# Head of an eight-core graph-attention kernel: first weight in three chunks, second group's moments and load reordered, warm-up spread between the first transposes

## The chip, the cores and the metric

The kernel runs on one Trainium2 chip, on all 8 of its cores, 16 graphs on each. There is no traffic between the cores. The metric is the device time of the slowest core, in microseconds (us).

## The reference

The input is x, 128 graphs of 128 nodes with 384 features, and an adjacency matrix for each graph. Two graph layers follow one another, each as x = x + layer(relu(layernorm(x))). The first layer (L0) is itself applied twice (l = 0, 1). Cut to what matters here:

```python
h = jnp.maximum(_layernorm(x, axis=-1), 0.0)
for l in range(2):                                   # L0
    m_left = jnp.einsum('bsh,oh->bso', h, W_left[l])
    m_right = jnp.einsum('bsh,oh->bso', h, W_right[l])
    u_left = jnp.einsum('bih,bjh->bij', h, m_left) / temper
    u_right = jnp.einsum('bih,bjh->bij', h, m_right) / temper
    u = u_left * adj_tri + u_left * diag_mask + u_right * jnp.swapaxes(adj_tri, 1, 2)
    delta_exp_u = jnp.exp(u) * adj
    attention = delta_exp_u / (jnp.sum(delta_exp_u, axis=2, keepdims=True) + 1e-10)
    h_lin = jnp.einsum('bsh,oh->bso', h, W_lin[l]) + b_lin[l]
    ctx = jnp.matmul(attention, h_lin)
    h = jax.nn.relu(_layer_norm(ctx, ln_a[l], ln_b[l]))
x = x + h
```

The second layer (L1) has the same pattern once more, with softmax scores h h^T, three weights and biases, and a diagonal term. All of it is in float32.

## The kernel before, in words

Each core takes its 16 graphs in four groups of four (G = 4). A tile of a group holds 128 nodes on the partitions, with 4 graphs and 384 features along the free axis; the 384 features make three chunks of 128 (KC = 3). Layer l = 0 of L0 is called set A, layer l = 1 set B. The order in which PE goes through the steps is written out in the list `order` (L165 to L183): for the first group that is turn (transposes of the normalized input), project (h times W_left and W_right), values (h times W_lin), scores, and then the turn of the second group. The other engines each have a program of their own that follows this order by hand, and the engines meet at semaphores.

Every float32 product is made of three products of rounded parts. A tensor is split into a high part (a cast to float32r on ACT) and a low part (the difference, on DVE), and PE computes high x high, high x low and low x high. `split_product` (L330) issues these three for each of the three chunks, so 9 products make one result. This holds for the weights too. A weight is loaded by SyncE's queue into a staging buffer that is borrowed from a tile not in use yet (L116), ACT makes the high part in `weights_high` (L488, L491), DVE the low part in `weights_low` (L659, L662). Six weights belong to L0: 0, 1 and 2 are W_left, W_right and W_lin of set A, 3, 4 and 5 those of set B, which are first used after the first context. Each is 576 KB and is split as one 128x1152 tile.

The head of the program, which is the part around the change, goes as follows.

- **SyncE** issues the loads of the first four graphs one by one (L245), the weights 0 to 2 (L236), the adjacency of the first group (adj_tr and adj_n, L232, L233), the bias, and then waits until PE has done the first transposes (L251), since the load of the second group's x (L229) overwrites the same tile xin. Weights 3 to 5 and the three layer-norm constants follow. In later groups it loads adjacency and x by the same queue.
- **DVE** takes the moments of each of the four graphs (L716, L719), centres and scales it (L724), makes the low part of weight 0, the low parts of the transposed input (`turned_low`, L605), those of weights 1 and 2, and then, between the low parts of the projections (`pt_low`, L617), the moments of the second group (`front(1)`, L582 and L587), the low part of weight 3 and the centring of the second group (`centre`, L594). Each `pt_low` gives a PSUM bank free.
- **GpSimd** makes the inverse standard deviations (L860, L862), then the masks of the first group from the adjacency (L852, L853), then the second group's inverse.
- **ACT** casts weights 0 and 1, then applies relu to the transposed input into its high part (`turned`, L427), casts weight 2, and goes on with the casts of the projections (`pt_high`, L439), with weights 3, 4 and 5 between them.
- **PE** first runs 20 transposes of the identity (`keep_warm`, L397), whose result nobody reads. The first turn (L318) goes graph by graph, as each is centred. Then come 20 more such transposes, and then the first projection: six results j = 0 to 5, of which 0 to 2 use weight 0 and 3 to 5 weight 1 (L222). They go to three PSUM banks in turn, so j needs `pt_low` of j - 3. Before the scores PE waits for the low parts of the last three (L371 to L373).

Of the kernel before, what the change touches and what calls it, by code (L numbers as in the profile page):

```python
# [35 lines left out]
A, B = 0, 1  # L36
WARM_UP = 20
LN_EPS = 1e-5
# [12 lines left out]
def l0_phase(nc, kept, x, adj, adj_t, w_left, w_right, w_lin_t, b_lin, ln_cols, ln_a1, ln_b1, l1_consts, l1_weights, adj_diag, x2):  # L51
# [10 lines left out]
    with ExitStack() as ctx:  # L62
# [66 lines left out]
        consts_set = sem("consts_set")  # L129
        w_loaded, w_hi_ready, w_ready = sems("w_loaded", 9), sem("w_hi_ready"), sem("w_ready")  # L130
        l1_consts_loaded = sem("l1_consts_loaded")
# [75 lines left out]
        def norms(n, g):  # L207


            return g + (G if n == 2 else 1)  # L210

        def weight_hi(n):

            return w_hi[n // 3 % 2][n % 3][:]
# [12 lines left out]
        def _(sp):  # L227
# [7 lines left out]
            def load_weights(n, src):  # L235
                sp.dma_start(staging[n], src.rearrange("(k p) n -> p k n", p=P)).then_inc(w_loaded[n], 16)  # L236

# [8 lines left out]
            l0_weights = [w[s] for s in (A, B) for w in (w_left, w_right, w_lin_t)]  # L246
            for n in range(3):
                load_weights(n, l0_weights[n])
            load_adj(A, 0)
            sp.dma_start(bias[:], b_lin.partition_broadcast(P)).then_inc(bias_loaded, 16)  # L250
            wait_turned(A, 0)  # L251
            load_x(x_g[1])
            for n in range(3, 6):
# [4 lines left out]
            for t in range(1, groups):  # L258
# [26 lines left out]
                if t >= 2:  # L285

                    sp.wait_ge(x2_ready, t - 1)
                    sp.dma_start(x2_g[t - 2], xres[:]).then_inc(x2_stored, 16)

                    sp.wait_ge(x2_stored, 16 * (t - 1))  # L290
                else:

                    sp.wait_ge(w_ready, 6)
                sp.dma_start(xres[:], x_g[t - 1]).then_inc(xres_loaded, 16)
# [7 lines left out]
        def _(pe):  # L302
# [7 lines left out]
            def turn(s, g):  # L310
                src = (xin, c[A])[s]
                if (s, g) == (A, 0):

                    banks = [open_bank("ht", s, g, k) for k in range(KC)]
                    for i in range(G):
                        pe.wait_ge(z0_ready, i + 1)
                        for k, (bank, full) in enumerate(banks):
                            mm = pe.transpose(bank[:, i * S:(i + 1) * S], src[:, i, k * P:(k + 1) * P], ident[:])  # L318
                            if i == G - 1:
                                mm.then_inc(full, 1)  # L320
                    return

# [18 lines left out]
            def project(s, g, parts):  # L341
                def wait_split(k):

                    _, _, empty, use = bank_of("ht", s, g, k)
                    pe.wait_ge(*((empty, use) if s == A else (ht_lo_ready, KC * g + k + 1)))

                for j in parts:
                    m, w = split_of(s, g, j)
                    if g == 0:

                        pe.wait_ge(w_ready, 3 * s + w + 1)
                    bank, full = open_bank("pt", s, g, j)
                    cut = slice(m * P, (m + 1) * P)
                    split_product(bank[:], [
                        ((w_hi[s][w][:, k, cut], w_lo[s][w][:, k, cut]), (ht_hi[set_of(s, g)][:, k, :], ht_lo[set_of(s, g)][:, k, :]))
                        for k in range(KC)], wait_split if j == 0 else None).then_inc(full, 1)

            def values(s, g, graphs):
                if g == 0:

                    pe.wait_ge(w_ready, 3 * s + 3)
                for i in graphs:
# [40 lines left out]
            for step, s, g, parts in order:  # L403
                if (step, s, g) == ("project", A, 0):
                    keep_warm(WARM_UP)
                if step == "turn":
# [11 lines left out]
        def _(act):  # L418
# [69 lines left out]
            def weights_high(n):  # L488

                act.wait_ge(w_loaded[n], 16)  # L490
                act.copy(weight_hi(n), staging[n]).then_inc(w_hi_ready, 1)  # L491

            weights_high(0)
            weights_high(1)
            turned(A, 0)
            weights_high(2)
            pt_high(A, 0, ALL[:2])
            weights_high(3)
            pt_high(A, 0, ALL[2:3])
            weights_high(4)  # L500
            pt_high(A, 0, ALL[3:4])
            weights_high(5)
            pt_high(A, 0, ALL[4:])
            val_high(A, 0, (0,))
            turned(A, 1)
            exponential(A, 0)
# [68 lines left out]
        def _(dve):  # L575
# [83 lines left out]
            def weights_low(n):  # L659

                dve.wait_ge(w_hi_ready, n + 1)
                dve.tensor_tensor(weight_lo(n), staging[n], weight_hi(n).bitcast(F32), ALU.subtract).then_inc(w_ready, 1)  # L662

            def front(g):
# [79 lines left out]
            pt_low(A, 0, ALL[3:])  # L744

            dve.wait_ge(bias_loaded, 16)

            dve.wait_ge(w_ready, 1)
# [1078 lines left out]
```

## Time and profile before

| What | us |
|---|---|
| Time before, median of 3 runs | 361.63 |
| The three runs | 360.38, 361.63, 364.05 |
| Profiled execution, span of its slowest core (core 3) | 362.1 |
| Span of its fastest core (core 2) | 354.8 |
| PE busy on core 3 | 335.5 (93%) |
| DVE / ACT / GpSimd busy on core 3 | 270.8 / 168.9 / 207.4 |

A time is that of the slowest of the eight cores. A span goes from the first to the last instruction of a core. The profiled execution has no other time than its spans; that of its slowest core stands 0.5 us above the median and between the three runs. Busy time of PE says only that products are in flight. In rows, a column "idle before <-releaser" tells how long the engine was idle ahead of the instruction and what ended it. A transfer's time to landing counts from its issue.

### The profile page before, as it was taken

To read this page: it belongs to the slowest core of one execution; us is meant where nothing else is said; L and a number is where in the kernel's file an instruction comes from. 1 tells how busy PE (TensorE), PEld (TensorE's weight loads), DVE (VectorE), ACT (ScalarE), POOL (GpSimd) and SP (SyncE) were. 2 spreads that over 40 slices of the span, in tenths; PEclk is the share of its full clock that TensorE was granted. 3 is DMA by queue.
4 is the path that set the end of the run, shared out by engine and by line. 5 is a ranking of instruction groups with operands and counts; after the bars stand their busy time and mean duration, and the time that the engine had idled before them with its cause. 6 is when DMAs were issued, how large, how long until landed. Compare 5 with 4: busy or idle time off the path is not lost. (4 is left out here: it accounts for less than half of the span.)

```text
span 362.1 us, 5203 instructions; the slowest of 8 cores (354.8 to 362.1 us)
## 1 busy us (share of the span) xinstructions
PE 335.5 (93%) x1880; PEld 310.5 (86%) x1880; DVE 270.8 (75%) x570; ACT 168.9 (47%) x327; POOL 207.4 (57%) x216
## 2 busy tenths in 40 slices
PE   5959999999999999999999899889999999996980
PEld 4747988989989989989989889889989999995970
DVE  4636575675664788764868875939999889999987
ACT  1515345545536535528462767356606706606220
POOL 4021373250580494654577352647948998977984
PEclk9896999999999999999999999989999999999695
DMA  7980062010080000056200371031082010430213
GB/s 169 275 242 27 1 188 104 3 58 0 6 243 10 1 0 2 0 166 212 67 1 0 81 226 59 0 116 31 13 261 105 1 31 0 142 122 0 89 65 110
DMA packets 26538, 29.19 MB, mean 81 GB/s; under 512 B 1296, under 2 KB 26256, under 8 KB 26512
## 3 DMA queue, kind: packets, MB, share of 16 engines
q1 hardware_dynamic: 26368, 28.65, 25.7%
q8 instruction: 15, 0.25, 0.3%
q10 hardware_dynamic: 144, 0.20, 0.1%
q14 instruction: 11, 0.09, 0.1%
HBM read 23.34 MB, written 5.51 MB: 80 GB/s over the span
## 5 line engine op out<-in xcount | busy, mean ns | idle before, releaser
L879 POOL TENSOR_TENSOR val_lo<-val,val_hi 128x384 fp32r<-128x384 f32 x31 | 31.3, 1015 | 49.2 <-ACT val_hi L446 48.9
L617 DVE TENSOR_TENSOR pt_lo<-pp,pt_hi 128x512 fp32r<-128x512 f32 x48 | 32.5, 684 | 30.0 <-ACT pt_hi L439 30.0
L439 ACT CAST pt_hi<-pp 128x512 fp32r<-128x512 f32 x48 | 28.1, 586 | 51.4 <-PE pp L338 51.4
L1190 PE MATMUL l_pq<-kept_w_hi,ht_split 128*128 128x384 f32 x144 | 50.2, 348 | 0.1
L1191 PE MATMUL l_pq<-kept_w_lo,ht_split 128*128 128x384 f32 x144 | 49.4, 343 | 0.0
L1192 PE MATMUL l_pq<-kept_w_hi,ht_split 128*128 128x384 f32 x144 | 49.4, 343 | 0.0
L1657 POOL TENSOR_TENSOR l_val_lo<-l_val,l_val_hi 128x384 fp32r<-128x384 f32 x32 | 33.1, 1058 | 5.1 <-ACT l_val_hi L1267 5.1
L446 ACT CAST val_hi<-val 128x384 fp32r<-128x384 f32 x32 | 16.1, 514 | 32.5 <-DVE val L630 32.2
L1190 PEld LDWEIGHTS l_pq<-kept_w_hi,ht_split 128*128 128x128 f32 x144 | 28.1, 195 | 0.6 <-DVE l_val L1360 0.6
L1191 PEld LDWEIGHTS l_pq<-kept_w_lo,ht_split 128*128 128x128 f32 x144 | 28.0, 195 | 0.0
L1192 PEld LDWEIGHTS l_pq<-kept_w_hi,ht_split 128*128 128x128 f32 x144 | 27.8, 193 | 0.0
L852 POOL TENSOR_TENSOR m_right<-adj_n,after 128x512 f32<-128x512 f32 x8 | 10.8, 1355 | 25.2 <-DMA adj_n<-in_adj 25.2
L887 POOL TENSOR_TENSOR eu<-um 128x512 f32<-128x512 f32 x7 | 9.0, 1289 | 27.1 <-DVE um L642 27.1
L630 DVE TENSOR_TENSOR val<-pq,bias 128x384 f32<-128x384 f32 x32 | 17.1, 551 | 9.2 <-PE pq L338 9.2
L336 PE MATMUL pp<-ht_hi_a,kept_w_hi 128*128 128x512 f32 x54 | 21.3, 394 | 0.0
L338 PE MATMUL pp<-ht_hi_a,kept_w_lo 128*128 128x512 f32 x54 | 21.3, 394 | 0.0
L337 PE MATMUL pp<-ht_lo_a,kept_w_hi 128*128 128x512 f32 x54 | 21.3, 394 | 0.0
L337 PE MATMUL pp<-ht_split,w_hi 128*128 128x512 f32 x54 | 21.1, 390 | 0.0
L338 PE MATMUL pp<-ht_split,w_lo 128*128 128x512 f32 x54 | 21.1, 390 | 0.0
L1267 ACT CAST l_val_hi<-l_val 128x384 fp32r<-128x384 f32 x32 | 14.8, 509 | 13.4 <-DVE l_val L1360 13.4
L336 PE MATMUL pp<-ht_split,w_hi 128*128 128x512 f32 x54 | 21.0, 389 | 0.0
L1360 DVE TENSOR_TENSOR l_val<-l_pq,l_bias 128x384 f32<-128x384 f32 x32 | 16.3, 543 | 5.1 <-PE l_pq L1192 5.1
(232 smaller groups left out, 1057.6 us busy)
## 6 DMA issues: line engine op xcount, KB each, us to landing
xres<-in_x SPq DMA_DIRECT2D x4, 768.0 KB, 5.1
xin<-x_scratch SPq DMA_DIRECT2D x4, 768.0 KB, 5.3
xin<-in_x SPq DMA_DIRECT2D x3, 768.0 KB, 8.8
x_scratch<-xres SPq DMA_DIRECT2D x3, 768.0 KB, 3.7
adj_tr<-in_adj_t SPq DMA_DIRECT2D x8, 256.0 KB, 4.7
adj_n<-in_adj SPq DMA_DIRECT2D x8, 256.0 KB, 4.7
l_xres<-x_scratch SPq DMA_DIRECT2D x2, 768.0 KB, 6.3
out<-l_xres SPq DMA_DIRECT2D x2, 768.0 KB, 3.5
```

The source lines that it names most:

```text
L336: pe.matmul(out, l_hi, r_hi, start=(n == 0), stop=False)
L337: pe.matmul(out, l_hi, r_lo, start=False, stop=False)
L338: mm = pe.matmul(out, l_lo, r_hi, start=False, stop=(n == last))
L439: act.copy(pt_hi[:, m, w, :], bank[:]).then_inc(pt_hi_ready[s], 1)
L617: dve.tensor_tensor(pt_lo[:, m, w, :], bank[:], pt_hi[:, m, w, :].bitcast(F32), ALU.subtract).then_inc(empty, 1)
L630: dve.tensor_tensor(val[:, i, :], bank[:, 0:H], bias[:, s, :], ALU.add).then_inc(empty, 1)
L879: pool.tensor_tensor(val_lo[:, i, 0:H], val[:, i, :], val_hi[:, i, 0:H].bitcast(F32), ALU.subtract).then_inc(val_lo_ready[s], 1)
L1190: pe.matmul(out_ap, l_hi, r_hi, start=(n == 0), stop=False)
L1191: pe.matmul(out_ap, l_hi, r_lo, start=False, stop=False)
L1192: mm = pe.matmul(out_ap, l_lo, r_hi, start=False, stop=(n == last))
L1360: dve.tensor_tensor(out_buf[:, i, 0:H], bank[:, 0:H], bias[:, w, :], ALU.add).then_inc(empty, 1)
L1657: pool.tensor_tensor(val_lo[w][:, i, 0:H], val[w][:, i, :], val_hi[w][:, i, 0:H].bitcast(F32), ALU.subtract).then_inc(val_lo_ready, 1)
```

## The change

It touches the head of the L0 phase only. Its parts:

1. Weight 0 is loaded, cast and split into its low part in three chunks of 192 KB (128x384) rather than at once. The first projection (j = 0) waits chunk by chunk. The counts of the semaphore w_ready rise by two (`weights_done`), and weights 6 to 8 share semaphores with 3 to 5 (`loaded_of`).
2. SyncE's queue: the load of the second group's x moves ahead of the first group's adjacency and the bias, and weights 3 to 5 wait until that load has landed.
3. ACT: weight 1's cast comes after the high parts of the transposed input, weight 2's after two casts of the projection, and weights 3 to 5 after the first value cast, ahead of the second group's turned.
4. DVE: the second group's moments come after `pt_low` of j = 3 rather than of j = 0, its centring after that of j = 4; weight 3's low part moves behind the first masked scores.
5. PE: 32 warm-up transposes at the start rather than 20, then 6, 3, 3 and 9 behind the first turn's four graphs rather than 20 ahead of the projection (53 rather than 40 in all).

```diff
-WARM_UP = 20
+WARM_UP = 32
+WARM_BETWEEN = (6, 3, 3, 9)
...
+        def loaded_of(n):
+            return (w_loaded[n - 1], 16) if n < 6 else (w_loaded[n - 4], 32)
+        def weights_done(n):
+            return n + KC
...
             l0_weights = [w[s] for s in (A, B) for w in (w_left, w_right, w_lin_t)]
-            for n in range(3):
+            for k in range(KC):
+                sp.dma_start(staging[0][:, k, :], l0_weights[0][k * P:(k + 1) * P, :]).then_inc(first_loaded[k], 16)
+            for n in range(1, 3):
                 load_weights(n, l0_weights[n])
+            wait_turned(A, 0)
+            load_x(x_g[1])
             load_adj(A, 0)
             sp.dma_start(bias[:], b_lin.partition_broadcast(P)).then_inc(bias_loaded, 16)
-            wait_turned(A, 0)
-            load_x(x_g[1])
+            sp.wait_ge(x_loaded, 16)
             for n in range(3, 6):
                 load_weights(n, l0_weights[n])
...
                                 mm.then_inc(full, 1)
+                        keep_warm(WARM_BETWEEN[i])
...
+                def wait_first(k):
+                    pe.wait_ge(w_ready, k + 1)
+                    wait_split(k)
...
-                if (step, s, g) == ("project", A, 0):
-                    keep_warm(WARM_UP)
...
-            weights_high(0)
+            for k in range(KC):
+                act.wait_ge(first_loaded[k], 16)
+                act.copy(weight_hi(0)[:, k, :], staging[0][:, k, :]).then_inc(w_hi_ready, 1)
+            turned(A, 0)
             weights_high(1)
-            turned(A, 0)
+            pt_high(A, 0, ALL[:2])
             weights_high(2)
-            pt_high(A, 0, ALL[:2])
-            weights_high(3)
-            pt_high(A, 0, ALL[2:3])
-            weights_high(4)
-            pt_high(A, 0, ALL[3:4])
-            weights_high(5)
-            pt_high(A, 0, ALL[4:])
+            pt_high(A, 0, ALL[2:])
             val_high(A, 0, (0,))
+            for n in range(3, 6):
+                weights_high(n)
             turned(A, 1)
...
-            weights_low(0)
-            turned_low(A, 0)
+            first_weights_low(0)
+            first_weights_low(1)
+            turned_low(A, 0, (0,))
+            first_weights_low(2)
+            turned_low(A, 0, (1, 2))
             weights_low(1)
+            pt_low(A, 0, ALL[:2])
             weights_low(2)
-            pt_low(A, 0, ALL[:1])
+            pt_low(A, 0, ALL[2:4])
             front(1)
-            pt_low(A, 0, ALL[1:2])
-            weights_low(3)
-            pt_low(A, 0, ALL[2:3])
+            pt_low(A, 0, ALL[4:5])
             centre(2, 1, xin, z_ready[A])
-            pt_low(A, 0, ALL[3:])
+            pt_low(A, 0, ALL[5:])
...
             masked(A, 0)
+            weights_low(3)
             turned_low(A, 1)
```

## Rows read from the trace of the kernel before

**Rows 1.** Spans and granted clock of the cores: the fastest and the slowest

```profile
core 2: 354.8 us, clock 0.978
core 3: 362.1 us, clock 0.961
```

**Rows 2.** Timeline, PE: first score product on core 2, then on core 3

```profile
29.10 0.36 PE L336 MATMUL pq<-pt_hi,ht_split 128*128 128x256 f32 x1
...
36.10 0.35 PE L336 MATMUL pq<-pt_hi,ht_split 128*128 128x256 f32 x1
```

**Rows 3.** Timeline of core 3, 17 to 36 us: start, duration, engine, operation

```profile
17.27 0.59 ACT L439 CAST pt_hi<-pp 128x512 fp32r<-128x512 f32 x1 [1.24 <-PE pp L338]
...
18.38 0.68 DVE L617 TENSOR_TENSOR pt_lo<-pp,pt_hi 128x512 fp32r<-128x512 f32 x1
...
24.50 1.94 DVE L582 BATCH_NORM_STATS2 stats<-xin 128x6 f32<-128x384 f32 x4 [5.44 <-DMA xin<-in_x]
...
27.22 1.02 POOL L862 TENSOR_TENSOR inv_in<-inv_in,num 128x4 f32<-128x4 f32 x1
...
27.58 0.77 PE L336 MATMUL pp<-ht_split,kept_w_hi 128*128 128x512 f32 x1 [4.05 <-DVE pt_lo L617]
...
29.32 1.64 DVE L594 TENSOR_SCALAR xin<-xin,mv_in,inv_in 128x384 f32<-128x384 f32 x4
...
34.45 0.34 PE L336 MATMUL pq<-kept_w_hi,ht_split 128*128 128x384 f32 x1
```

**Rows 4.** Timeline of core 3, 9 to 18 us: the same columns

```profile
9.76 0.48 DVE L724 TENSOR_SCALAR xin<-xin,mv_in,inv_in 128x384 f32<-128x384 f32 x1 [0.44 <-POOL inv_in L862]
9.97 1.15 ACT L491 CAST kept_w_hi<-val 128x1152 fp32r<-128x1152 f32 x1 [7.89 <-DMA val<-in_l_w_left]
...
11.16 1.36 DVE L662 TENSOR_TENSOR kept_w_lo<-val,kept_w_hi 128x1152 fp32r<-128x1152 f32 x1 [0.93 <-ACT kept_w_hi L491]
...
12.36 1.16 ACT L491 CAST kept_w_hi<-c 128x1152 fp32r<-128x1152 f32 x1 [1.23 <-DMA c<-in_l_w_right]
...
14.04 1.89 DVE L605 SCALAR_TENSOR_TENSOR ht_split<-pp,ht_split 128x512 fp32r<-128x512 f32 x3 [1.52 <-ACT ht_split L427]
...
14.87 1.17 ACT L491 CAST kept_w_hi<-xres 128x1152 fp32r<-128x1152 f32 x1
14.88 0.47 PE L336 MATMUL pp<-ht_split,kept_w_hi 128*128 128x512 f32 x1 [0.65 <-DVE ht_split L605]
...
15.66 0.40 PE L336 MATMUL pp<-ht_split,kept_w_hi 128*128 128x512 f32 x1
...
17.77 0.39 PE L336 MATMUL pp<-ht_split,kept_w_hi 128*128 128x512 f32 x1
```

**Rows 5.** Transfers issued by core 3, first 40 us: KB each, us from issue to landing

```profile
bias<-in_l_b_lin SPq DMA_DIRECT2D x1, 384.0 KB, 14.0
```

**Rows 6.** Timeline, GpSimd: the first masks on core 3

```profile
17.91 1.71 POOL L852 TENSOR_TENSOR m_right<-adj_n,after 128x512 f32<-128x512 f32 x1 [8.19 <-DMA adj_n<-in_adj]
...
19.57 0.64 POOL L853 TENSOR_SCALAR_AFFINE_SELECT m_left<-adj_tr 128x512 f32<-128x512 f32 x1
```

**Rows 7.** Timeline, GpSimd: the second mask on core 4

```profile
17.66 1.76 POOL L853 TENSOR_SCALAR_AFFINE_SELECT m_left<-adj_tr 128x512 f32<-128x512 f32 x1
```

**Rows 8.** Timeline, PE: the first warm-up on core 3, then on core 2

```profile
1.59 4.53 PE L397 MATMUL pq<-ident 128*128 128x128 f32 x20 [1.59 <-POOL ident L839]
...
1.59 3.78 PE L397 MATMUL pq<-ident 128*128 128x128 f32 x20 [1.59 <-POOL ident L839]
```

**Rows 9.** Timeline of core 3: last low part, first context product

```profile
47.45 0.84 DVE L647 TENSOR_TENSOR eu_lo<-eu,eu_hi 128x512 fp32r<-128x512 f32 x1 [0.30 <-ACT eu_hi L456]
...
52.66 0.34 PE L336 MATMUL pq<-val_hi,eu_hi 128*128 128x386 f32 x1
```

**Rows 10.** Timeline, PE, core 5: the product behind its stall

```profile
25.89 0.48 PE L336 MATMUL pp<-ht_split,kept_w_hi 128*128 128x512 f32 x1 [1.98 <-DVE pt_lo L617]
```

**Rows 11.** Stretches of core 5: busy time by engine, then clock, DMA share, GB/s

```profile
27.00:30.50 3.50, 3.50 (x10) 2.65 (x9) 3.50 (x7) 3.32 (x5) 0.00 (x0) 0.53 0.28 101
```

More of the change, by code:

```diff
@@ L129, in l0_phase @@
         consts_set = sem("consts_set")
-        w_loaded, w_hi_ready, w_ready = sems("w_loaded", 9), sem("w_hi_ready"), sem("w_ready")
+        w_loaded, w_hi_ready, w_ready = sems("w_loaded", 5), sem("w_hi_ready"), sem("w_ready")
+        first_loaded = sems("first_loaded", KC)
         l1_consts_loaded = sem("l1_consts_loaded")
@@ L235, in load_weights @@
             def load_weights(n, src):
-                sp.dma_start(staging[n], src.rearrange("(k p) n -> p k n", p=P)).then_inc(w_loaded[n], 16)
+                sp.dma_start(staging[n], src.rearrange("(k p) n -> p k n", p=P)).then_inc(loaded_of(n)[0], 16)
             def wait_turned(s, g):
@@ L291, in _ @@
                 else:
-                    sp.wait_ge(w_ready, 6)
+                    sp.wait_ge(w_ready, weights_done(5))
                 sp.dma_start(xres[:], x_g[t - 1]).then_inc(xres_loaded, 16)
@@ L345, in wait_split @@
                     pe.wait_ge(*((empty, use) if s == A else (ht_lo_ready, KC * g + k + 1)))
+                def wait_first(k):
+                    pe.wait_ge(w_ready, k + 1)
+                    wait_split(k)
                 for j in parts:
                     m, w = split_of(s, g, j)
-                    if g == 0:
-                        pe.wait_ge(w_ready, 3 * s + w + 1)
+                    if g == 0 and 3 * s + w > 0:
+                        pe.wait_ge(w_ready, weights_done(3 * s + w))
                     bank, full = open_bank("pt", s, g, j)
@@ L355, in project @@
                         ((w_hi[s][w][:, k, cut], w_lo[s][w][:, k, cut]), (ht_hi[set_of(s, g)][:, k, :], ht_lo[set_of(s, g)][:, k, :]))
-                        for k in range(KC)], wait_split if j == 0 else None).then_inc(full, 1)
+                        for k in range(KC)], (wait_first if (s, g) == (A, 0) else wait_split) if j == 0 else None).then_inc(full, 1)
             def values(s, g, graphs):
                 if g == 0:
-                    pe.wait_ge(w_ready, 3 * s + 3)
+                    pe.wait_ge(w_ready, weights_done(3 * s + 2))
                 for i in graphs:
@@ L488, in weights_high @@
             def weights_high(n):
-                act.wait_ge(w_loaded[n], 16)
+                act.wait_ge(*loaded_of(n))
                 act.copy(weight_hi(n), staging[n]).then_inc(w_hi_ready, 1)
-            weights_high(0)
+            for k in range(KC):
+                act.wait_ge(first_loaded[k], 16)
+                act.copy(weight_hi(0)[:, k, :], staging[0][:, k, :]).then_inc(w_hi_ready, 1)
+            turned(A, 0)
             weights_high(1)
-            turned(A, 0)
+            pt_high(A, 0, ALL[:2])
             weights_high(2)
-            pt_high(A, 0, ALL[:2])
-            weights_high(3)
-            pt_high(A, 0, ALL[2:3])
-            weights_high(4)
-            pt_high(A, 0, ALL[3:4])
-            weights_high(5)
-            pt_high(A, 0, ALL[4:])
+            pt_high(A, 0, ALL[2:])
             val_high(A, 0, (0,))
+            for n in range(3, 6):
+                weights_high(n)
             turned(A, 1)
@@ L659, in weights_low, with first_weights_low @@
             def weights_low(n):
-                dve.wait_ge(w_hi_ready, n + 1)
+                dve.wait_ge(w_hi_ready, weights_done(n))
                 dve.tensor_tensor(weight_lo(n), staging[n], weight_hi(n).bitcast(F32), ALU.subtract).then_inc(w_ready, 1)
+            def first_weights_low(k):
+                dve.wait_ge(w_hi_ready, k + 1)
+                dve.tensor_tensor(weight_lo(0)[:, k, :], staging[0][:, k, :], weight_hi(0)[:, k, :].bitcast(F32),
+                                  ALU.subtract).then_inc(w_ready, 1)
             def front(g):
@@ L733, in _ @@
                 first_centre(i)
-            weights_low(0)
-            turned_low(A, 0)
+            first_weights_low(0)
[3 more added lines that the diff above has]
+            turned_low(A, 0, (1, 2))
             weights_low(1)
+            pt_low(A, 0, ALL[:2])
             weights_low(2)
-            pt_low(A, 0, ALL[:1])
+            pt_low(A, 0, ALL[2:4])
             front(1)
-            pt_low(A, 0, ALL[1:2])
-            weights_low(3)
-            pt_low(A, 0, ALL[2:3])
+            pt_low(A, 0, ALL[4:5])
             centre(2, 1, xin, z_ready[A])
-            pt_low(A, 0, ALL[3:])
+            pt_low(A, 0, ALL[5:])
             dve.wait_ge(bias_loaded, 16)
-            dve.wait_ge(w_ready, 1)
+            dve.wait_ge(w_ready, KC)
             values_out(A, 0, (0,))
             masked(A, 0)
+            weights_low(3)
             turned_low(A, 1)
```

## Prediction

> **What bounds the kernel now.** I read the spans of the cores first, then a timeline of PE on every core, then the head of the slowest core engine by engine, then its transfers and its clock. The spans go from 354.8 us on core 2 to 362.1 on core 3 [rows 1]. The reader is to see that this spread of 7.3 is made before 40 us. The first score product starts at 29.10 on core 2 and at 36.10 on core 3 [rows 2]; from there to the end core 2 takes 354.8 - 29.1 = 325.7 and core 3 326.0. I made the same subtraction on the other six cores, and all eight lie between 325.6 and 326.0. So what follows the first scores is a block of constant length, PE is busy nearly all through it, and the time of a core is the start of its first scores plus 325.9. The change touches only what comes ahead, so the question is where that start goes on the slowest core.
>
> On core 3 the head has three losses. The projection starts at 14.88, although the last graph was centred at 10.24 [rows 4]: ACT first casts weight 0 (9.97) and weight 1, which it gets at 12.36, and only behind that (13.52) comes the relu of the transposed input, whose first low part starts at 14.04. Second, after four of the six results PE stands for 4.05 us [rows 3]: it needs the bank that DVE frees, and DVE sits in the second group's moments, 5.44 us idle until x lands at 24.50. Third, the clock then falls: the last two results, 18 products, take from 27.58 to 34.45, 6.87 us, where nine take 17.77 - 15.66 = 2.11 at the full clock [rows 3, 4], so 2.65 are lost to the 1.2 GHz level. Core 2 has neither stall nor fall there, which is why it ends first.
>
> **The change part by part, on core 3.** Chunks of weight 0. Cast and low part are the same work in three pieces, 1.15/3 = 0.39 and 1.36/3 = 0.46 each [rows 4]; two more instructions on either engine cost an estimated 0.05 each. All of weight 0 is there at 9.97, so ACT is done with it by 10.4, and the relu no longer waits for weight 1. The last transposes start right behind 10.24; a first relu takes about 0.5 (13.52 to 14.04), so the first high part is ready near 11.2. DVE: two chunk low parts 10.25 to 11.2, low part of turned chunk 0 (1.89/3 = 0.63) to 11.85, third weight chunk to 12.3, the two other turned chunks to 13.55. PE starts at 11.9, its second and third triples (0.70 each) wait for DVE, and result 0 is complete at 13.6 + 0.7 + 0.1 = 14.4, against 14.88 + 2.19 = 17.07 before. That gains 2.7. Bounds: 3.0 if only the first triple waits, 1.6 if PE or ACT are a whole microsecond later than this.
>
> Results 1 to 5. Weight 1's cast now stands behind the relu, from 12.4 to 13.5, its low part is ready at 15.0, and result 3 needs it at 18.6: hidden by 3.6. Weight 2, landed at 14.87, is cast behind two casts of results (17.4 to 18.5), and its low part is ready at 19.9 where values need it at 25: hidden. Bank 0 is freed near 16, bank 1 near 18.1, bank 2 near 20.6, each ahead of need. So PE runs 14.4 + 5 x 2.11 = 24.95 and values, nine products in 1.6 (34.45 to 36.10 [rows 2, 3]), to 26.55, and the stall of 4.05 and the low clock behind it are gone.
>
> What is late next. Result 3 ends at 20.75; its cast (0.59) and low part (0.68) [rows 3] bring DVE to 22.3. Then come the moments, which need x. Before, x landed 4.2 after the bias (issued at 6.3, + 14.0 = 20.3 [rows 5]; 24.50 - 20.3). Now it follows weight 2, issued once the transposes are done near 11, while the queue still holds weight 2 until 14.87. So I take 14.9 + 4.2 = 19.1; as low bound 18, as high bound 24.5, its place of before. At 19.1 it is hidden by 3 us. From the first statistic to GpSimd's inverse takes 28.24 - 24.50 = 3.74, so 26.0; centring 1.64 to 27.65; the low part of result 5, put behind it, 0.68 to 28.3; scores start at 28.4. PE thus waits 1.8 where it had no such wait. That gives back a part of the gain: 36.1 - 28.4 = 7.7 net, where without this wait it would be 9.5.
>
> GpSimd. The second group's inverse stands behind the first masks, and their adjacency is moved behind x. adj_n landed at 17.91, 3.0 after weight 2; now 19.1 + 3.0 = 22.1. The masks took 1.71 + 0.64 = 2.35 [rows 6], so they end at 24.45, 0.2 ahead of the moments (24.65). With 1.76 for the second mask, as on core 4 [rows 7], they end at 25.6 and cost 0.9. I take the lower value, since on core 3 the second mask of 0.64 ran while DVE was idle, and in the new place DVE does statistics or PSUM work. The Trainium skill (GPSIMD Engine Reference, Specifications) says that GpSimd shares its SBUF interfaces with VectorE and that the two get in each other's way when VectorE has two SBUF inputs. By that rule the masks end at 24.45, as moments read one; had weight 3's low part stayed there, it would be 25.6.
>
> Weights 3 to 5. They wait for x (19.1) and then stand behind adjacency and bias, which fill the queue until about 24.5; the bytes up to weight 5 are the same, so it should land near 30. ACT casts the three behind the first value cast (29.7), 3 x 1.15 to 33.3. The second turn starts at 28.4 + 4.3 = 32.7, so this costs turned at most 0.3, and weight 3's low part costs DVE 1.36 ahead of turned_low. Both are covered: the first context starts at 52.66 and its last input is ready at 48.29 [rows 9], 4.4 of slack; if that cover were gone, 1.4 would be the price.
>
> Warm-up. Twenty transposes took 4.53 on core 3 and 3.78 on core 2 [rows 8], so 0.23 each at the low level, and an estimated half of that once the clock is up. Thirty-two end between 7.4 and 8.9, the first graph is centred at 7.7. With 6, 3 and 3 between the graphs PE reaches the last graph at 10.2 to 10.8 where it is ready at 10.24. I charge 0.3. Bounds: 0 and 1.0, a clock that comes up as late as a core can have it.
>
> Sum: 362.1 - 7.7 + 0.3 = 354.7. The other cores follow the same chain from their own last centring (9.1 to 10.3), so all eight end between 353 and 355. The span of 362.1 is the profiled execution's time; the median shown is 361.6, and I leave the 0.5 between them out, as the three runs spread by 3.7.
>
> **The rivals.**
> - The clock falls in the new wait. Core 5 stood 1.98 us, and soon after ran a stretch of 3.5 us at 0.53 [rows 10, 11], price half of it, 1.7. Three cores with shorter stalls kept their clock. My wait of 1.8 is close to core 5's, and one core of eight suffices: 356.4.
> - The masks become the bound. If adj_n lands at 23.5 and the masks take 1.71 + 1.76, they end at 27.0, 2.3 behind the moments: 357.0. For it speaks that GpSimd's order was not changed with the queue's; against it the 3.0 us between weight 2 and adj_n.
> - Transposes don't raise the clock. Then 32 + 12 spare and 12 true ones at 0.23 run from 1.59 to 14.3, the last turn is 3.7 later than here, and the time is 358.4. Rows 8 speak against it: core 2's twenty were faster than core 3's at equal work. The Trainium skill (TensorE: Matmul & The Clock Gate, Part 4: PE-mode transpose) says that the full rate does not engage for transposes; by it this rival would hold, and the trace disagrees with its 3.78.
> - Slower than before: x lands no earlier (24.5), as core 3's transfers are held up by others and not by their order. Scores then start at 24.5 + 3.74 + 1.64 + 0.68 + 0.1 = 30.7, and weights 3 to 5, now issued only at 24.5, land 14.0 later as the bias did, with 2.4 more for each further one (weight 0 to weight 1: 9.97 to 12.36), the last at 43.3. Its cast, turned and turned_low (1.15 + 1.6 + 0.6) end at 46.7; the second group's projection, before at 52.66 - 6.3 = 46.3, could start at 45.3 but PE would have been there at 40.9, 4.4 idle, and pay 2.65 of low clock: 362.1 - 1.0 + 2.65 = 363.7. It decides once weight 5 lands behind some 43. Against it: the queue was full from 2 to 24 us and served in order, weights 0, 1, 2 and adj_n landing 2.4 to 3.0 apart.
> - Better than forecast: x's centring is not what the scores wait for, by a shorter DVE chain; PE's own work then sets 26.6, that is 352.8.
>
> **How the numbers follow.** Forecast 0.55, clock 0.20, masks 0.10, better 0.08, transposes 0.04, slower 0.03. The likeliest gives 354.7. The range leaves out the last three but their edges: 353.0 to 357.5. About 1% (3.6 us) can be told from no change here. Faster by more than that, below 358.0, are forecast, clock, masks and better, 0.93, less 0.01 for two of them at once: 0.92. The transposes' rival and that 0.01 give 0.05 within 1%, and 0.03 are left for slower.
>
> **What would show it.** Right: the first scores of all cores between 27 and 29 and 325.9 from there; the projection's first product near 12; no PE wait on a result's low part before the scores, and one of 1 to 2 us there, ended by DVE; x landing near 19 with DVE not waiting on it; masks ending near 24.5; spans of the cores within 2 us of each other. Wrong: DVE idle on x, GpSimd busy with masks when the moments are done, a granted clock near 0.5 behind the scores' wait, or ACT waiting for weights 3 to 5 with PE idle ahead of the second projection.

## The result, and the profile after

The changed kernel takes 356.9 us (median of four runs, 356.8 to 357.1). The kernel before had 362.6, now with a fourth run beside the three known ahead of the prediction. The ratio is 0.985, with a 95% interval from 0.982 to 0.989, so the change is faster by 1.5%. Some executions of any of these kernels run in a slower state, in which the cores of a die show a lower clock; all times given here leave those out. The forecast was 354.7 with a range of 353.0 to 357.5: the time is inside, near its upper end, and the gain of 5.7 us is smaller than the 7.4 that the prediction had against the profiled execution.

The spans of the cores, which went from 354.8 to 362.1 [rows 1], now lie within 1.8 us. The slowest is core 5:

```profile
core 0: 353.7 us, clock 0.982
...
core 5: 355.4 us, clock 0.981
core 6: 353.6 us, clock 0.983
```

Runs come with the span of each core besides their time. The time is always 1.7 to 1.9 above the span of the slowest core, in this kernel, in the one before and in every experiment. The profiled execution of before thus had a time near 363.9, at the top of its runs, and not 0.5 above the median, as I had put it.

The timeline of core 5, which answers to [rows 4] and [rows 3] (start, duration, engine, line; idle before and its releaser in brackets; other rows left out):

```profile
8.34 0.52 ACT L515 CAST kept_w_hi<-val 128x384 fp32r<-128x384 f32 x1 [6.25 <-DMA val<-in_l_w_left]
...
9.84 1.00 ACT L515 CAST kept_w_hi<-val 128x384 fp32r<-128x384 f32 x2 [0.99 <-DMA val<-in_l_w_left]
...
9.91 0.48 DVE L749 TENSOR_SCALAR xin<-xin,mv_in,inv_in 128x384 f32<-128x384 f32 x1 [0.44 <-POOL inv_in L890]
...
10.31 1.02 DVE L686 TENSOR_TENSOR kept_w_lo<-val,kept_w_hi 128x384 fp32r<-128x384 f32 x2
...
10.81 1.58 ACT L446 ACTIVATE ht_split<-pp 128x512 fp32r<-128x512 f32 x3
...
11.45 0.69 DVE L624 SCALAR_TENSOR_TENSOR ht_split<-pp,ht_split 128x512 fp32r<-128x512 f32 x1
...
12.52 1.28 DVE L624 SCALAR_TENSOR_TENSOR ht_split<-pp,ht_split 128x512 fp32r<-128x512 f32 x2
...
15.03 0.59 ACT L458 CAST pt_hi<-pp 128x512 fp32r<-128x512 f32 x1 [1.59 <-PE pp L354]
...
22.55 1.93 DVE L601 BATCH_NORM_STATS2 stats<-xin 128x6 f32<-128x384 f32 x4
```

The projection's first product on this core (timeline, PE):

```profile
12.28 0.47 PE L352 MATMUL pp<-ht_split,kept_w_hi 128*128 128x512 f32 x1 [0.30 <-DVE ht_split L624]
```

On the eight cores it starts at 11.5 to 12.7, where core 3 had 14.88 [rows 4]. The first chunk of weight 0 is cast at 8.34, before all graphs are centred (10.39). The relu starts at 10.81 and no longer stands behind weight 1. The cast of result 0 is at 15.03, where it was at 17.27 [rows 3]. The second group's moments start at 22.55 without a bracket: DVE does not wait for x, which lands 6.8 us after its issue at 11.03, at 17.8.

Then the place where PE now waits (timeline of core 5, PE, first score product; then DVE behind the inverse):

```profile
28.70 0.36 PE L352 MATMUL pq<-pt_hi,ht_split 128*128 128x256 f32 x1 [1.63 <-DVE pt_lo L636]
```

```profile
26.31 1.65 DVE L613 TENSOR_SCALAR xin<-xin,mv_in,inv_in 128x384 f32<-128x384 f32 x4 [0.84 <-POOL inv_in L890]
27.88 0.68 DVE L636 TENSOR_TENSOR pt_lo<-pp,pt_hi 128x512 fp32r<-128x512 f32 x1
```

The old stall of 4.05 us is gone; in its place is one of 1.63 ahead of the scores, because the low part of result 5 stands behind the centring. All eight cores show it, 1.63 to 1.65 long. The first scores start at 27.98 to 29.16, where they started at 29.10 to 36.10 [rows 2].

GpSimd on core 5 (timeline), which answers to [rows 6]: the masks end at 23.7, and the bracket of the next row shows that GpSimd then waits 1.32 for DVE's moments. So the masks hold nothing up. (DVE does wait 0.84 for the inverse that GpSimd makes from these moments, as the bracket of the centring above shows.)

```profile
21.77 1.29 POOL L880 TENSOR_TENSOR m_right<-adj_n,after 128x512 f32<-128x512 f32 x1 [11.90 <-DMA adj_n<-in_adj]
23.02 0.64 POOL L881 TENSOR_SCALAR_AFFINE_SELECT m_left<-adj_tr 128x512 f32<-128x512 f32 x1
24.98 0.20 POOL L888 TENSOR_TENSOR inv_in<-mv_in,num 128x4 f32<-128x4 f32 x1 [1.32 <-DVE mv_in L606]
```

Last, what follows the first scores. It was 325.6 to 326.0 on all cores. It is now 325.6 to 325.9 on five of them, but 326.1, 326.2 and 326.7 on cores 1, 7 and 5. In the second layer GpSimd waits on four cores (1, 2, 5 and 7) for the first adjacency, by 0.27 to 0.45, which it did nowhere before. On core 5 this ends in a fall of the clock (timeline of GpSimd and PE, then PE's stretch with its busy time, clock, DMA share and GB/s):

```profile
237.11 1.22 POOL L1692 TENSOR_SCALAR_AFFINE_SELECT l_m_lr<-l_adj_tr 128x512 f32<-128x512 f32 x2 [0.45 <-DMA l_adj_tr<-in_adj_t]
...
243.97 0.44 PE L1218 MATMUL l_pq<-kept_w_hi,ht_split 128*128 128x384 f32 x1 [1.78 <-DVE l_val L1388]
```

```profile
244.50:248.50 4.00, 4.00 (x16) 0.57 0.00 0
```

PE has a pause at this place on other cores too, 1.30 long on the four where GpSimd did not wait. On core 5 it is 1.78, and the clock falls behind it; on core 1 it is 1.73, and the clock stays at 1.00.

### The profile page after: what moved, and what is told of

Read it like the earlier page. It is cut to its first block and busy times, and to the rows that moved or that the text cites. A ratio compares the mean times of both kernels' runs of the same rounds, so it can differ in the third digit from the quotient of the medians.

```text
span 355.4 us, 5235 instructions; the slowest of 8 cores (353.6 to 355.4 us)
## 1 busy us (share of the span) xinstructions
PE 330.3 (93%) x1893; PEld 306.2 (86%) x1893; DVE 270.6 (76%) x572; ACT 169.1 (48%) x329; POOL 209.3 (59%) x216
## 5 line engine op out<-in xcount | busy, mean ns | idle before, releaser
L907 POOL TENSOR_TENSOR val_lo<-val,val_hi 128x384 fp32r<-128x384 f32 x31 | 31.3, 1015 | 41.1 <-ACT val_hi L465 40.6
L636 DVE TENSOR_TENSOR pt_lo<-pp,pt_hi 128x512 fp32r<-128x512 f32 x48 | 32.5, 684 | 29.4 <-ACT pt_hi L458 29.4
L880 POOL TENSOR_TENSOR m_right<-adj_n,after 128x512 f32<-128x512 f32 x8 | 10.9, 1359 | 36.1 <-DMA adj_n<-in_adj 36.1
L465 ACT CAST val_hi<-val 128x384 fp32r<-128x384 f32 x32 | 16.1, 514 | 32.7 <-DVE val L649 32.5
L1218 PEld LDWEIGHTS l_pq<-kept_w_hi,ht_split 128*128 128x128 f32 x144 | 27.5, 191 | 3.1 <-DVE l_val L1388 3.1
L1220 PEld LDWEIGHTS l_pq<-kept_w_hi,ht_split 128*128 128x128 f32 x144 | 27.6, 192 | 0.0
L915 POOL TENSOR_TENSOR eu<-um 128x512 f32<-128x512 f32 x7 | 10.0, 1432 | 27.5 <-DVE um L661 27.5
```

Of the source, the lines that this page charges most:

```text
L636: dve.tensor_tensor(pt_lo[:, m, w, :], bank[:], pt_hi[:, m, w, :].bitcast(F32), ALU.subtract).then_inc(empty, 1)
L907: pool.tensor_tensor(val_lo[:, i, 0:H], val[:, i, :], val_hi[:, i, 0:H].bitcast(F32), ALU.subtract).then_inc(val_lo_ready[s], 1)
L1218: pe.matmul(out_ap, l_hi, r_hi, start=(n == 0), stop=False)
L1220: mm = pe.matmul(out_ap, l_lo, r_hi, start=False, stop=(n == last))
```

## The experiments

Each was timed in four to eleven runs beside the kernel before on the same chip, whose median there was 362.4 to 362.7. Times are medians. The table gives, worked out from the profiled execution of each, the start of the first scores (mean of the eight cores, and the latest) and the range of the block behind it. The block behind is the time from a core's first scores to its end. These two are to be read first, as a time alone mixes them.

| Kernel | time | first scores, mean / latest | block behind |
|---|---|---|---|
| before | 362.6 | 31.8 / 36.1 | 325.6 to 326.0 |
| changed | 356.9 | 28.5 / 29.2 | 325.6 to 326.7 |
| centring last | 355.7 | 26.5 / 26.9 | 325.6 to 326.9 |
| old load order | 359.1 | 28.7 / 29.8 | 325.6 to 328.7 |
| moments early | 355.9 | 27.2 / 27.9 | 325.7 to 326.8 |
| reordering alone | 359.4 | 30.5 / 31.3 | 325.6 to 327.2 |
| whole weight | 359.8 | 30.2 / 31.8 | 325.6 to 327.3 |
| whole load, chunks | 358.6 | 29.3 / 31.1 | 325.6 to 326.3 |
| old warm-up | 359.1 | 30.0 / 30.6 | 325.7 to 328.1 |
| no warm-up after the start | 359.6 | 30.3 / 31.2 | 326.1 to 328.2 |
| centring last, adjacency first | 354.9 | 26.8 / 27.4 | 325.6 to 326.0 |
| before, adjacency first | 363.5 | 32.0 / 33.2 | 325.6 to 326.0 |
| changed, adjacency first | 356.3 | 28.5 / 29.0 | 325.5 to 325.9 |
| all three | 355.8 | 27.1 / 28.0 | 325.5 to 326.0 |

**Centring last.** The wait ahead of the scores was put down to the order on DVE. One edit tests this.

```diff
-            pt_low(A, 0, ALL[4:5])
+            pt_low(A, 0, ALL[4:])
             centre(2, 1, xin, z_ready[A])
-            pt_low(A, 0, ALL[5:])
```

> The changed kernel with one edit: the second group's centring stands behind the low part of result 5 instead of ahead of it. Changed kernel: time 356.9, scores wait 1.6 on every core. If the centring is what the scores wait for, the wait goes to under 0.2, first scores start near 26.5 to 27.5, the second turn's input is ready ahead of need (centred near 28.5, turn near 31), and the time is 1.6 lower, 355.3. Rival, that another late wait (second turn, or masks) takes its place: the time is within 0.5 of 356.9 and PE waits at the second turn.

Measured: 355.7, ratio 0.981 (0.978 to 0.984). The wait is gone on all cores (core 7, PE, values and first score product; no bracket is left) and scores start at 26.1 to 26.9:

```profile
26.02 0.34 PE L354 MATMUL pq<-kept_w_hi,ht_split 128*128 128x384 f32 x1
26.29 0.35 PE L352 MATMUL pq<-pt_hi,ht_split 128*128 128x256 f32 x1
```

The scores are somewhat earlier than the 26.5 to 27.5 expected, but the time fell by 1.2, not 1.6, as the block behind grew, to 326.7 to 326.9 on five cores. Core 7 shows the place, in the second layer (GpSimd's timeline):

```profile
235.43 1.22 POOL L1691 TENSOR_SCALAR_AFFINE_SELECT l_m_lr<-l_adj_tr 128x512 f32<-128x512 f32 x2 [1.19 <-DMA l_adj_tr<-in_adj_t]
```

**The old load order.**

```diff
-            wait_turned(A, 0)
-            load_x(x_g[1])
             load_adj(A, 0)
             sp.dma_start(bias[:], b_lin.partition_broadcast(P)).then_inc(bias_loaded, 16)
-            sp.wait_ge(x_loaded, 16)
+            wait_turned(A, 0)
+            load_x(x_g[1])
```

> The changed kernel with only the order of SyncE's queue as before: adjacency and bias ahead of the second group's x. If the load order is worth what the prediction says, x lands at 20 to 24.5 instead of 18 to 19, DVE stands up to 2 us for it on the slowest cores (moments start at 22.6 now), scores start up to 2 us later there, and a fall of the clock may add 1.7: time 358.5 to 360.5, spans of the cores spread by 2 to 4. Rival, that the later place of the moments alone suffices: time 356.9 within 0.5.

Measured: 359.1, so the order of the queue is worth 2.2. In the profiled execution DVE waits for x on only two cores, 0 and 7, and they are the slowest, at 356.8 and 358.1. DVE on core 7, then stretches of PE's work there (busy, clock, DMA share, GB/s):

```profile
23.25 1.94 DVE L599 BATCH_NORM_STATS2 stats<-xin 128x6 f32<-128x384 f32 x4 [1.36 <-DMA xin<-in_x]
```

```profile
20.00:26.00 6.00, 6.00 (x30) 1.00 0.98 264
26.00:29.40 3.40, 0.33 (x2) 0.88 0.29 105
29.40:36.00 6.60, 6.59 (x33) 0.54 0.00 1
```

DVE waits 1.36 for x, PE then stands 3.1 ahead of the scores rather than 1.6, and what follows runs at 0.54 of the full clock. Core 0, with a pause of 3.2, shows the same for a shorter time. So a transfer late by 1.4 costs this core 1.5 and, by the clock, a further 2.9: its block behind the first scores is 328.7.

**Moments early, x early.**

```diff
-            pt_low(A, 0, ALL[:2])
+            pt_low(A, 0, ALL[:1])
+            front(1)
+            pt_low(A, 0, ALL[1:2])
             weights_low(2)
-            pt_low(A, 0, ALL[2:4])
-            front(1)
-            pt_low(A, 0, ALL[4:5])
+            pt_low(A, 0, ALL[2:5])
```

> The changed kernel, but DVE takes the second group's moments behind the low part of result 0, as before, with weight 2's low part behind result 1's. If what counted was that x lands early, moments run at 18 to 20, result 4 waits at most 0.5, centring is done before result 5 and the wait ahead of the scores shrinks: time 355.5 to 357. If the place of the moments on DVE is what removed the old stall of up to 4 us, it comes back by 1.5 or more: time above 358.5.

Measured: 355.9, 1.1 faster than the changed kernel. With x early, the late place of the moments is thus not needed against the stall of before. The run with the old load order shows the other half: with x late but the moments behind result 3, no result waited for a bank either, and the late x showed ahead of the scores. So either step alone removes the stall among the results, and only the early x also removes its cost. With x there at 16 to 18, the early place is even the better one, since the centring is over sooner (the wait ahead of the scores is 0 to 0.6).

**The reordering alone, in the kernel before.** Loads, moments, low parts and ACT's weights 3 to 5 as in the change, but weight 0 whole, weight 1 cast ahead of turned, and the old warm-up:

```diff
+            wait_turned(A, 0)
+            load_x(x_g[1])
             load_adj(A, 0)
             sp.dma_start(bias[:], b_lin.partition_broadcast(P)).then_inc(bias_loaded, 16)
-            wait_turned(A, 0)
-            load_x(x_g[1])
+            sp.wait_ge(x_loaded, 16)
...
             weights_low(1)
+            pt_low(A, 0, ALL[:1])
             weights_low(2)
-            pt_low(A, 0, ALL[:1])
+            pt_low(A, 0, ALL[1:4])
             front(1)
...
```

> The kernel before with only the reordered load, moments, casts and low parts (no chunks, old warm-up, weight 1 cast ahead of turned). By the sum: result 0 still ends near 17 (18.4 where weight 1 lands late), scores follow 14 us later, near 31 to 32.5 on all cores, time 359 to 360.5, so 2 to 3.5 below the kernel before and 2 to 3.5 above the changed one. Rival, that the warm-up and the chunks brought the gain and the order nothing: time 362 to 363.

Measured: 359.4, ratio 0.991 (0.988 to 0.993). The time is as expected, and 3.0 of the 5.7 are there. But the first scores, at 29.7 to 31.3, are over a microsecond earlier than the 31 to 32.5 expected, and the block behind is up to 327.2, with GpSimd waiting up to 0.94 for the second layer's first adjacency. So the number was met partly by two misses that cancel.

**Weight 0 whole.** Load, cast and low part in one piece, all else as changed.

```diff
-            for k in range(KC):
-                sp.dma_start(staging[0][:, k, :], l0_weights[0][k * P:(k + 1) * P, :]).then_inc(first_loaded[k], 16)
+            sp.dma_start(staging[0], l0_weights[0].rearrange("(k p) n -> p k n", p=P)).then_inc(first_loaded[0], 16)
...
-            first_weights_low(0)
-            first_weights_low(1)
-            turned_low(A, 0, (0,))
-            first_weights_low(2)
-            turned_low(A, 0, (1, 2))
+            weights_low(0)
+            turned_low(A, 0)
```

> The changed kernel with weight 0 loaded, cast and split whole. All else as changed (356.9). By the chain of DVE the low part of weight 0 (1.36) stands in one piece ahead of turned's, result 0 ends 0.7 to 0.8 later, and with it everything: time 357.7. Rival A, that the chunks bring the 2.7 of the projection's earlier start: 359.6. Rival B, that they bring nothing and only the order of ACT's casts counts: 356.9 within 0.2.

Measured: 359.8, 2.8 above the changed kernel, where I had expected 0.8; the size is that of rival A, but not by its reason alone. On the slowest core (6) DVE waits for ACT's cast of the whole weight, which could only start at 10.91, and the clock falls during the results (DVE, then PE's stretch):

```profile
12.10 1.36 DVE L678 TENSOR_TENSOR kept_w_lo<-val,kept_w_hi 128x1152 fp32r<-128x1152 f32 x1 [1.46 <-ACT kept_w_hi L512]
13.38 1.88 DVE L621 SCALAR_TENSOR_TENSOR ht_split<-pp,ht_split 128x512 fp32r<-128x512 f32 x3
```

```profile
15.40:19.00 3.60, 3.60 (x12) 0.63 0.90 276
```

PE had stood 2.0 just ahead of the projection there, for the low part of the turned input. Cores 2 and 4, with 1.9 and 2.8, are late in the same way, though cores 1, 5 and 7, with 1.8, are not. So a late low part costs twice: by itself, and by the clock on those cores where it falls behind the pause.

**Whole load, chunks on ACT and DVE.** As the changed kernel, but with the single load of the run above, and each cast waiting for it.

```diff
-                act.wait_ge(first_loaded[k], 16)
+                act.wait_ge(first_loaded[0], 16)
```

> The changed kernel with weight 0 loaded by one transfer, but still cast and split in three chunks. Changed 356.9, whole weight throughout 359.8. If the early landing of the first chunks counts (first cast at 7.6 against 10.2), the three casts now stand together between the landing and turned, the projection starts as late as with the whole weight, and the time is 359.5 to 360.5. If it was the chunks on DVE, between turned's low parts, that counted: 357 to 357.8.

Measured: 358.6, between the two expectations: 1.7 of the 2.8 need the early landing, the rest is the cutting on the engines. Neither alternative holds alone. On its slowest core (6) PE pauses for 2.2 ahead of the projection, and the clock is at 0.50 from 15 to 17; so here too a part of the price is the clock.

**The old warm-up, and none after the start.**

```diff
-WARM_UP = 32
-WARM_BETWEEN = (6, 3, 3, 9)
+WARM_UP = 20
+WARM_BETWEEN = (0, 0, 0, 20)
```

> The changed kernel with the warm-up as before (20 at the start, 20 behind the last transposes). Twenty transposes end 2.2 to 4.4 after the last true one near 10.6, so the projection starts at 12.8 to 15 instead of 11.5 to 12.7, but DVE would finish its first low parts meanwhile, so PE then runs its three triples without waits: results 1.0 to 2.5 later, time 357.9 to 359.4. Rival, that the clock matters and not the number: no change where the clock is high, a fall of the clock near 9 to 12 on most cores as before.

Measured: 359.1, projection at 13.4 to 14.5 rather than 11.5 to 12.7. The clock falls while PE transposes, as the expectation's rival had it. Core 1, PE's stretch:

```profile
9.00:12.00 3.00, 2.60 (x13) 0.50 0.90 279
```

Seven of the eight cores show 0.50 within 9 to 12. Core 4's record stays at 1.00, but its last twenty transposes take 4.05, where twenty took 2.56 on core 1 of the kernel before at a clock of 1.00; a record can miss a fall, and the durations show it. The last twenty take 2.6 to 4.1 in all, where the nine of the changed kernel take 1.15 to 1.36.

With (0, 0, 0, 0):

> The changed kernel with 20 transposes at the start and none after them. If the spare transposes hold the clock up for the projection, the granted clock falls to 1.2 GHz near 9 on most cores and the first one or two results run at half speed: 1.5 to 3 later, time 358.4 to 360. If the true transposes and the products keep it up by themselves: 356.9 within 0.5.

Measured: 359.6. Here the projection starts in time (11.7 to 12.8), but at the low clock. Core 5, PE by stretches:

```profile
8.00:12.00 4.00, 3.11 (x12) 0.50 0.92 288
12.00:15.00 3.00, 2.38 (x6) 0.50 0.63 98
15.00:18.50 3.50, 3.50 (x11) 0.56 0.90 256
```

All eight cores are slow here; on core 2, whose record stays at 1.00, products of the first result take 0.63 each, against 0.40 at the full clock. Core 5 in the changed kernel (all five engines before the clock, PE first) stays at the full clock:

```profile
9.00:12.00 3.00, 2.98 (x27) 2.64 (x25) 2.44 (x6) 2.16 (x5) 0.80 (x2) 1.00 0.93 290
12.00:15.00 3.00, 2.59 (x10) 1.89 (x11) 3.00 (x5) 1.43 (x2) 0.00 (x0) 1.00 0.66 136
```

In time the warm-up is worth 2.2 against the old one and 2.7 against the start alone. By the table 1.5 and 1.8 of these are the head's: with the old warm-up the clock falls during the turn and the twenty behind it are in the way of the projection; with none, the projection itself runs at the low clock; six, three, three and nine avoid both. The rest is the wait in the second layer, which these runs have more of than the changed kernel. With the old warm-up GpSimd stands 1.48 for it on core 1, PE then pauses for 2.81, and the clock is at 0.50 from 248 to 251. The block of 328.1 makes this core the slowest, though its scores start as early as the mean:

```profile
239.44 1.22 POOL L1692 TENSOR_SCALAR_AFFINE_SELECT l_m_lr<-l_adj_tr 128x512 f32<-128x512 f32 x2 [1.48 <-DMA l_adj_tr<-in_adj_t]
```

The expectation of 357.9 to 359.4 was thus met partly for other reasons than the one given in it: its rival, the fall of the clock, came too.

**The second layer's first adjacency.** On the kernel with the centring last, the load of adj_tr moved ahead of x:

```diff
+                    if t == 0:
+                        sp.dma_start(adj_tr[:], adj_t_g[0]).then_inc(adj_loaded, 16)
                     sp.dma_start(xin[:], x_g[t + 1]).then_inc(x_loaded, 16)
-                if t == 0:
-                    sp.dma_start(adj_tr[:], adj_t_g[0]).then_inc(adj_loaded, 16)
```

> The changed kernel with the centring behind the low part of result 5, and in L1's first iteration the load of the first adjacency ahead of that of x. The run with the centring alone had a time of 355.8, its first scores at 26.1 to 26.9, and 325.6 to 326.9 from there to the end, GpSimd standing up to 1.2 for this adjacency. If that transfer, slowed because the cores now reach it together, is what gives the gain back, the rest goes to 325.6 to 326.1 on all cores, and the time to 354.6 to 355.1. Rival, that the wait comes from something else or that x, now behind, is late in its place: 355.8 or more, rest unchanged.

Measured: 354.9, ratio 0.978 (0.974 to 0.981), the fastest version. GpSimd on core 7 no longer waits, and the block is 325.6 to 326.0 on all cores:

```profile
234.41 1.23 POOL L1691 TENSOR_SCALAR_AFFINE_SELECT l_m_lr<-l_adj_tr 128x512 f32<-128x512 f32 x2
```

The same edit alone, in the kernel before and in the changed one:

> The kernel before, with the load of L1's first adjacency ahead of that of x in L1's first iteration, nothing else. In the profile of before no core waited for this adjacency, as the cores came to it up to 7 us apart. If the wait in the changed kernel is there because all cores now reach these two loads within 2 us, this edit does nothing here: time 362.5 within 0.8. Rival, that this order costs something on its own: 0.5 to 1 lower than the kernel before, as in the changed one.

> The changed kernel with that same edit alone. Of the changed kernel's cores four waited 0.3 to 0.4 for this adjacency and one had 326.7 from its first scores to the end where 325.6 is the least. With the edit the rest is 325.6 to 326.1 on all cores and the time 0.5 lower, 356.4 (0.2 to 0.8 lower counts as that). Rival: no difference.

Measured: 363.5 in the kernel before, a ratio of 1.002 (0.999 to 1.005). This is 1.0 above the 362.5 expected and so just outside its 0.8, but no difference from the kernel beside it can be told. In the changed kernel it is 356.3, 0.6 below its 356.9, with the block at 325.5 to 325.9 on all cores. The two were timed on different occasions, and their kernels before differed by 0.2; the shorter block is the firmer sign. So the wait came in with the change. Among the profiles that kept x ahead of the adjacency it is absent only in the kernel before, where the cores' first scores are spread by 7.0, and is there in all those with a spread of 2.8 or less. That the cores slow each other's transfers when they reach them together fits this, but is not shown: no run shifts one core against another.

**All three.** The fastest version with the moments early as well:

> The changed kernel with the centring behind the low part of result 5, L1's first adjacency ahead of its x, and the moments of the second group early (behind result 0's low part). With the first two alone the time was 354.9 and no core waited ahead of the scores, so PE's own work sets them: if that is so, moving the moments early brings nothing more, 354.9 within 0.5. If DVE's later places still held something back, it is 1 lower, like the move alone was from the changed kernel (356.9 to 355.9).

Measured: 355.8, so 0.9 slower, a miss to the other side. On cores 0, 1, 2 and 6 results now wait 0.2 to 0.5 for a low part behind the moments, which start when x lands (19.02 on core 1, idle 2.35):

```profile
19.02 1.94 DVE L601 BATCH_NORM_STATS2 stats<-xin 128x6 f32<-128x384 f32 x4 [2.35 <-DMA xin<-in_x]
```

Once the centring is out of the way, the early moments have nothing left to win, and a late x has something to lose. That accounts for at most 0.5 of the 0.9; the rest stays open. One more thing shows on that core: the second mask, which in this order runs beside weight 2's low part, takes 1.77, where it took 0.64 beside the moments.

```profile
21.87 1.35 DVE L681 TENSOR_TENSOR kept_w_lo<-xres,kept_w_hi 128x1152 fp32r<-128x1152 f32 x1
...
21.94 1.77 POOL L880 TENSOR_SCALAR_AFFINE_SELECT m_left<-adj_tr 128x512 f32<-128x512 f32 x1
```

The Trainium skill (GPSIMD Engine Reference, Specifications) has GpSimd and VectorE contend where VectorE has two SBUF inputs, as that low part has, and these two durations agree.

## Why the prediction was right, and where it was not

**The block behind the first scores.** The step that turned the question into one place, 325.9 us behind a start, held to 0.3 in the kernel before and on five of eight cores after. It missed that the block could grow by 0.8: a transfer in the second layer came late by 0.3 to 0.45 on four cores, and on core 5 the longer pause that it brought was followed by a low clock, which ends as 326.7. The run that removes this wait from the changed kernel is 0.6 faster, and no core's block is above 325.9 there.

**The chain to the first scores.** Put for core 3 it was 28.4, or 28.7 with the 0.3 for the warm-up; core 3 starts at 28.23, core 5 at 28.70, and the latest, core 2, at 29.16. On core 5: moments 22.55 (22.3 said), x at 17.8 (19.1), masks ended at 23.7 (24.45), centring at 26.31 (26.0), a PE wait of 1.63 (1.8). The chunk low parts took 0.51 each rather than 0.46. No core had a fall of the clock at this wait.

**The level.** The step that failed is the last of the sum: that the profiled execution's span is its time and stands 0.5 above the median. The time is the span plus 1.7, and that execution was near the top of its runs. The span forecast of 354.7 met 355.4, but a span is not the metric. With 1.7 added, the forecast would have been 356.4. A reader of the single profile sees 6.7 less span; the medians differ by 5.7. Of the 2.2 by which the time lies above the forecast, 1.7 are this step. That it still fell inside the range is luck in part, as the range was not made for an error in the level.

**The warm-up.** I charged it 0.3 as a cost. Against the old warm-up it gains 1.5 in the head, 2.2 in time. The start of the projection at 11.9 already supposed that nothing stood between the last transposes and the projection and that the clock was up; both are the new warm-up's doing, and I booked them under the chunks. The terms of the sum are thus right in total for the start, not one by one.

**The chunks.** The 2.7 for an earlier result 0 came true on core 3 itself, where its cast went from 17.27 to 14.55; on core 5, the slowest, it is at 15.03. It is the joint doing of chunks, ACT's order and warm-up: the whole weight delays the scores by 1.7 in the mean and 2.7 on the latest core, the whole load by 0.8 and 2.0. So the early landing of the first chunks counts for about half of it, the cutting on the engines for the rest; the sum had named only the relu's place behind weight 1.

**The load order and the moments.** The stall was put down to x and to the moments in front of a bank's release, and both belong to it: undoing either alone does not bring it back. The order of the queue is worth 2.2, nearly all of it on the one or two cores that get x late. The later place of the moments, which the sum took as it was, costs 1.1 once x is early. The parts don't add: 2.2 for the queue, 2.8 for the chunks and 2.2 for the warm-up are 7.2, minus 1.1 is 6.1, where 5.7 were measured, as each undoing can bring its own low clock or more of the wait in the second layer, and only the slowest core counts.

**The rivals.** None came in its place: not the clock in the new wait, nor the masks, nor the late x, nor a better chain than forecast. The clock's fall behind a pause came all the same, on one core and in the second layer, where the prediction had not looked. The rival by which transposes don't raise the clock fell the hardest; they hold it up, as the run without the spare ones after the start shows by its 0.50.

The Trainium skill (TensorE: Matmul & The Clock Gate, Part 4: PE-mode transpose) has it that transposes don't engage the full rate. The trace disagrees: in the changed kernel three take 0.49 us at a granted clock of 1.00, from 9.5 on, and the clock stays there.

## What to carry to other kernels

Where the cores' spans differ, look first for the one place that makes the difference; here the rest of 326 us was the same on all, and the whole question was when it starts. A transfer's place in a queue, the place of its consumer on an engine, and the clock behind a pause are one chain, and are best priced by undoing each alone, with the start and the block read beside the time: two of the expectations here were met in the number while their reason held only in part. When a change makes the cores arrive together, look for transfers further on that have become late, and take the offset between span and time from several runs before a level is forecast.

## What the runs showed of the hardware

A stall of PE may cost twice its length: 3.1 us ahead of the scores were followed by a stretch of 6.6 us at 0.54 of the full clock, and the core ended 4.3 behind the best of its run. The pauses of 1.6 ahead of the scores in the changed kernel had no such sequel on any of the eight cores. The length alone does not decide: in the second layer the clock fell behind a pause of 1.78 on one core and stayed up behind 1.73 on another, and with the old warm-up it stayed up behind 2.42 on core 0 and fell behind 2.81 on core 1.

The granted clock also had a third level. On core 7 of the changed kernel it stood at 0.81 for some five microseconds of warm-up and first turn, with all PE time filled (PE alone, by stretches):

```profile
8.00:12.00 4.00, 4.00 (x33) 0.81 0.91 295
```

Nine transposes took 1.36 us there and 1.15 on core 5. Core 6 had the same from about 7.8 to 12.8, which takes in the first products of its projection (from 11.52), and core 7 to 12.6. Both were at 1.00 from 13 on. What brings this level about is not shown.
